# Weight gradients of a memory layer: 16 whole-array product instructions per group in place of 64 on quarters of TensorE

**Profiler page.** The page is one execution under the profiler, slowest core; times in us unless marked ns, Lnnn a source line. Parts: engine busy times, 40 slices in busy tenths (PEclk is TensorE's granted clock), DMA queues, the critical chain, the costliest instruction groups (busy, mean ns, idle before and its releaser), DMA issues.

```text
span 315.9 us, 8955 instructions; the slowest of 8 cores (313.2 to 315.9 us)
## 1 busy us (share of the span) xinstructions
PE 270.6 (86%) x3756; PEld 168.5 (53%) x3756; DVE 209.7 (66%) x487; ACT 181.3 (57%) x343; POOL 43.0 (14%) x65
## 2 busy tenths in 40 slices
PE   1897669999899999787769979998998997999996
PEld 1242236666666666652558455554546563666663
DVE  1336847788888888645798957764465787555663
ACT  1499696666777775226758344667765444433440
POOL 8000300000000000015002011022410212030222
PEclk9999899999999999889987969999999999799999
DMA  6999100000000000000000000000000530143000
GB/s 147 273 295 203 41 3 3 4 4 4 4 4 2 5 4 5 4 0 2 0 0 1 2 0 1 2 0 0 2 2 8 119 82 2 30 123 81 0 15 14
DMA packets 7000, 11.80 MB, mean 37 GB/s; under 512 B 3056, under 2 KB 5776, under 8 KB 6832
## 3 DMA queue, kind: packets, MB, share of 16 engines
q1 hardware_dynamic: 6960, 11.23, 14.7%
HBM read 10.77 MB, written 0.45 MB: 36 GB/s over the span
## 4 chain that ended last, share of the span: by engine, by line
PE 58%; DVE 20%; ACT 9%; issue 8%; DMA 3%; POOL 1%; SPq 1%; DVEq 0%; ACTq 0%
PE P L1158 10%; PE P L782 7%; PE P L727 6%; PE P L1025 5%; PE P L770 5%; PE P L721 4%; PE P L1078 3%; PE P L1171 3%; DVE dz_rows L1618 3%; DMA x1f<-in_patches 3%; PE P L1065 2%; DVE dsum L1581 2%; PE P L1183 2%; PE P L706 2%; ACT pt L1438 2%
## 5 line engine op out<-in xcount | busy, mean ns | idle before, releaser
L1496 ACT ACTIVATE su<-P 128x448 f32<-128x448 f32 (+3 forms) x48 | 23.7, 497 | 39.0 <-PE P L1158 34.1
L1158 PE MATMUL P<-xm,wmh 128*128 128x448 f32 (+3 forms) x96 | 36.4, 381 | 2.9 <-DVE hh L1908 2.7
L1438 ACT ACTIVATE pt<-P 112x672 f32<-112x672 f32 (+3 forms) x44 | 27.3, 644 | 19.5 <-PE P L1065 19.1
L1908 DVE TENSOR_TENSOR hh<-su,P 128x448 f32<-128x448 f32 (+3 forms) x48 | 26.3, 560 | 13.9 <-ACT su L1496 11.4
L1158 PE MATMUL P<-xm,wml 128*128 128x448 f32 (+3 forms) x96 | 33.1, 347 | 0.0
L1025 PE MATMUL P<-kx,qx 128*112 128x336 f32 (+4 forms) x80 | 27.5, 391 | 4.4 <-DVE mx L1763 2.2
L1241 ACT ACTIVATE si<-P,fraw 128x512 f32<-128x512 f32 (+1 forms) x26 | 17.4, 669 | 20.4 <-PE P L721 20.4
L782 PEld LDWEIGHTS P<-dz_rows,xs_rows 64*64 64x64 f32 x768 | 22.2, 139 | 9.2 <-DVE dz_rows L1618 9.2
L1158 PEld LDWEIGHTS P<-xm,wmh 128*128 128x128 f32 (+1 forms) x96 | 17.9, 186 | 16.1 <-issue 5.4
L782 PE MATMUL P<-dz_rows,xs_rows 64*64 64x128 f32 x768 | 25.5, 283 | 0.0
L1065 PE MATMUL P<-qx,kx 128*112 128x336 f32 (+2 forms) x88 | 22.2, 347 | 3.4 <-ACT pt L1438 1.8
(11 more groups left out here) (230 smaller groups left out, 602.9 us busy)
## 6 DMA issues: line engine op xcount, KB each, us to landing
pt<-wts_rows SPq DMA_DIRECT2D x16, 112.0 KB, 3.1
x1f<-in_patches SPq DMA_DIRECT2D x2, 768.0 KB, 11.7
mraw<-in_w SPq DMA_DIRECT2D x2, 724.0 KB, 18.7
pt<-wts_rows SPq DMA_DIRECT2D x16, 84.0 KB, 2.7
x1f<-in_patches SPq DMA_DIRECT2D x1, 832.0 KB, 13.9
con<-in_con SPq DMA_DIRECT2D x1, 734.5 KB, 15.6
rope<-in_rope SPq DMA_DIRECT2D x1, 588.0 KB, 16.7
x1f<-in_patches SPq DMA_DIRECT2D x1, 512.0 KB, 8.4
```

The source lines that it names most:

```text
L1158: last = mm(P[0:m, b + n % 2, 0:width(c)], w[:, o:o + m], xm[j][:, tok_cols(c)], start=(w is wmh), stop=(w is wml))
L1438: nc.scalar.activation(pt[0:TP, (11 * i + n) % 2, 2 * hp:2 * hp + 2, q0:q1], P[0:TP, b:b + 2, unread:unread + q1 - q0], ACT.Exp, scale=flo ...
L1496: nc.scalar.activation(su[0:r, n % 2, 0:w], P[0:r, 2 + n % 2, 0:w], ACT.Silu).then_inc(S["silu_done"], 1)
L1908: V.tensor_tensor(hh[0:r, (8 * j + g) % 4, m % 3, 0:w], su[0:r, m % 2, 0:w], P[0:r, 4 + m % 2, 0:w], ALU.mult).then_inc(S["hh_ready"], 1)
```

**Timings so far.**

| what | value |
|---|---|
| time, median of 3 runs | 319.27 us (318.29 to 338.2) |
| profiled execution: its time, its span on the slowest core | 317.77 us, 315.9 us |
| mean granted TensorE clock of that core | 0.962 |
| PE busy, share of the span, instructions | 270.6 us, 86%, 3756 |
| PEld (weight loads) busy | 168.5 us, 53%, 3756 |
| DVE busy | 209.7 us, 66%, 487 |
| ACT busy | 181.3 us, 57%, 343 |
| gradient products (L782) busy, without the last group's | 25.5 us, 768 instructions |
| their share of the chain that ended last | 7% |

**Task.**

```python
h = tok(x)                                   # (16, 784, 64)
xn = layernorm(h)
keys, values = xn @ Wk, xn @ Wv
alr = sigmoid(xn @ Wlr + blr) * 0.1
def loss_fn(params):                         # two layers: x = x + silu(x @ W + b)
    preds = lmm(*params, keys)
    return sum(mean((preds - values) ** 2, -1) * alr)
gWs, gbs = jax.grad(loss_fn)((Ws, bs))       # the change is in how gWs, gbs are summed over tokens
nWs, nbs = adamw_step(Ws, gWs), adamw_step(bs, gbs)
h = h + lmm(nWs, nbs, xn @ Wq)
h = h + ffn_block(layernorm(h))              # attention, then 8 experts, top 2
```

**Patch.** The four quarter products of a tile of 128 token rows become one product of the whole array: 128 token rows as the contraction, all 128 columns of `xs_rows` as weights, 128 columns of `dz_rows` moving. The sum over both halves of the token rows is then formed in the array, in one PSUM bank; `gparts` shrinks from 256 to 128 columns, and the last addition writes `gsum` directly, so that the separate sum of the two parts goes.

```diff
-        gparts = sb("gparts", [128, 2, 2 * D])
+        gparts = sb("gparts", [128, 2 * D])
...
                 for t in tiles:
-                    for c in halves:
-                        for k, r in enumerate(halves):
-                            ins = mm(P[c, B_DZ + 1 - k, GRAD_AT:GRAD_AT + 2 * D], xs_rows[g % 2][r, t, c],
-                                     rows[r, t, :], start=opens and t == first, stop=closes and t == last)
+                    ins = mm(P[:, B_DZ, GRAD_AT:GRAD_AT + 2 * D], xs_rows[g % 2][:, t, :], rows[:, t, :],
+                             start=opens and t == first, stop=closes and t == last)
                 return ins
...
-                src = P[:, B_DZ:B_DZ + 2, GRAD_AT:GRAD_AT + 2 * D]
+                src, last = P[:, B_DZ, GRAD_AT:GRAD_AT + 2 * D], g == GROUPS - 2
                 if g:
                     dve.wait_ge(S["grad_added"], g)
-                    ins = V.tensor_tensor(gparts[:], gparts[:], src, ALU.add)
+                    ins = V.tensor_tensor(gsum[:] if last else gparts[:], gparts[:], src, ALU.add)
                 else:
                     ins = V.tensor_copy(gparts[:], src)
-                ins.then_inc(S["grad_added"], 1)
+                ins.then_inc(S["gsum_ready" if last else "grad_added"], 1)
...
             add_gradient(GROUPS - 2)
-            dve.wait_ge(S["grad_added"], GROUPS - 1)
-            V.tensor_tensor(gsum[:], gparts[:, 0, :], gparts[:, 1, :], ALU.add).then_inc(S["gsum_ready"], 1)
```

**Outcome.** The edit cost 0.57% of the run time.

The changed kernel takes 321.35 us (median of 8 runs, 320.26 to 323.12) against 319.36 us. The ratio is 1.0057, with a 95% interval of 1.0034 to 1.008: slower by 1.1 to 2.6 us. All ratios here leave out runs in which a die of the chip ran slower throughout; the medians given for the kernel before can contain such runs.

What follows compares the result with a forecast made beforehand. TensorE was taken to bound the gradient loop: 0.14 us spacing plus 0.06 us first load, 0.2 us a group, about 2.3 us in all, less 0.45 us at the end, +1.8 us on some 319: 320.9 us, range 318 to 324.5.

Steps and rivals of the forecast that it cites:

- 0.2 us more per group of tokens: Gradient loop: wider product spacing and longer first load together, 0.2 us a group, about 2.3 us in all.
- the passage from the gradient products to the quarter products behind them: Gradient loop: turning of the next rows follows straight behind the gradient products; no cost was put on it.
- the spacing of the products: Gradient products: 0.115 us apart against about 0.106 us a round; 15 gaps of 9 ns more, 0.14 us a group.
- The exposed first load: Start of each group's gradient products, behind the wait for the weighted rows: the first weight load takes 0.06 us more.
- The gain at the end: Loop's end, VectorE: addition shrinks from 0.42 to about 0.29 us, separate sum of 0.29 us goes; 0.45 us less.
- A gain of 0.15 us a group from hidden loads and cheaper issue: Gradient products: loads hide wholly, fewer instructions shorten issue gaps; with the end about 317 us; no chance of its own.
- A whole-array load that does not overlap its product: Gradient products: no overlap at 128 columns, about 0.1 us more for each of 16, some 19 us; slower by over 2%: 0.10.

Runs made afterwards that it cites:

- the same interleaving: Kernel before, quarter products kept, with four tiles, half of the silu turning, four tiles, the other half: 319.33 us, ratio 0.9999.

**Why the prediction was right, and where its parts were not.**

**The forecast time held, its composition did not.** 320.9 us with a range of 318 to 324.5 was forecast, a little slower within 2%; 321.35 against 319.36 us was measured (ratio 1.0057, 1.0034 to 1.008). The forecast of 0.2 us more per group of tokens held as a sum too: a group's period, from its first gradient product to that of the next group, went from 7.18 to 7.36 us. But that was luck: a term sized 0.10 us too large stood in for most of a term of 0.15 us that the prediction did not have.

**The main cause is a step that the prediction put at nothing: the passage from the gradient products to the quarter products behind them.** These quarter products turn the `silu` values into rows, and the prediction let them follow straight behind. Here a round is what runs side by side: four quarter products, two halves or one whole-array product. Among products of one shape the next weights are loaded while the last products stream: in the kernel before, the first load for the turning starts with the last round of gradient products. Behind products of another shape it waits: with whole-array products it starts 0.20 us after the last one has started. The second round of the turning then stands 0.31 us behind the last gradient round in place of 0.16 us, so each passage costs 0.15 us on the path. It is the shape and not the load's width or the order. With products of 128 rows by 64 columns, whose loads are as narrow as before, the gap stayed, and the period was 7.28 us, 0.10 us above that before (320.48 us). With a second passage out and back in each group, and no product more, the period rose by 0.35 us to 7.72 us (326.01 us, ratio 1.0189). With the same interleaving all in quarters it stayed at 7.18 us (319.33 us, ratio 0.9999). The Trainium skill says in "TensorEngine Tiling (Array Packing)", Tiling Modes, that a change of the tiling mode, unlike one of the tile, drains TensorE. The traces agree: in every run with a change of shape the next load comes only 0.07 or 0.08 us before the recorded end of the last product, against 0.28 or 0.29 us in the runs without.

**The step that was mis-sized: the spacing of the products.** The prediction put whole-array products 0.115 us apart, 9 ns more than a round of quarters, which makes 0.14 us a group. In single records the rounds of the kernel before start 109 ns apart and the whole-array products 112 ns apart: 14 gaps of 2.5 ns are 0.04 us. Both ends of the 9 ns came from averages. The round of quarters was put at 0.106 us from the length of a whole group, less 0.13 us for its first load; but that load delays the second round by only 0.05 us. The whole-array spacing was carried on from a late set of six whole-array products with loads of 112 columns and 64 moving columns, put at 0.108 us apart. In single records their first gap is 147 ns, with an exposed load in it, and the others are 98 ns: the fourth and the fifth, of 262 ns each, take 0.36 us together from 312.02 us on.

That the load's width paces such products was right: 98 ns for 112 columns is 0.875 ns a column, and 128 columns would make 112 ns (an estimate); 112 ns is what the whole-array products and those of 64 rows by 128 columns show. With loads of 64 columns, in quarters or with 128 rows, 128 moving columns come 109 ns apart. So the wide load is the slower of the two by only 2.5 ns.

**The exposed first load was sized rightly.** 0.06 us more was forecast; the second round starts 0.21 us behind the first in place of 0.16 us, 0.05 us more, and loads take 186 to 192 ns in place of 129 to 133 ns. They do so with 64 rows as with 128 (182 to 188 ns), which agrees with the Trainium skill, "TensorE: Matmul & The Clock Gate", Step-by-step: a load's time goes by its columns, not its rows.

**What was given back.** The three parts make 0.05 + 0.04 + 0.15 = 0.24 us a group, and 0.18 us was seen. The likely rest is some 0.05 us of slack in the kernel before: the products behind the turning wait for VectorE's second error term `dz2f`, and there it came last. From the timelines, it ended at 119.41 us and the next load came at 119.48 us; after the change these are 122.79 and 123.05 us. That last size is a difference of the others, and was not isolated by a run. The products of 128 rows by 64 columns agree with it: 0.15 us for the passage, 0.10 us in the period.

**The gain at the end was two thirds of its forecast.** 0.45 us was forecast for the shorter and the missing addition. From the start of the last addition of gradients in the banks to the first product that needs the sum it was 0.80 us (136.73 to 137.53) and is 0.50 us (140.81 to 141.31), so 0.30 us. The rest turned into a wait for the transposes that TensorE works off meanwhile.

**The sum.** At full clock and without the single longer periods told of at the end, the stretch from the first gradient product to the last went from 82.1 to about 84.55 us. Ten periods make 1.85 us of it, and 0.6 us comes from the last two groups, whose products are cut in two by a turning and so have one passage out and back more. Less 0.3 us at the end, 2.1 us are left for the 1.1 to 2.6 us measured.

**Both ways to the other side stayed away.** A gain of 0.15 us a group from hidden loads and cheaper issue would have needed rounds about 10 ns closer than the 109 ns before; in no shape did they come closer than 109 ns. A whole-array load that does not overlap its product would have cost 0.1 us each; they are 112 ns apart with loads of 192 ns.

**What to carry to other kernels.**

Count the passages between tile shapes in TensorE's order of work, not only the products: here each passage out of a shape cost 0.15 us on the path, and one out and back 0.35 us, as much as three products of 128 columns. Four quarter products side by side took 109 ns a round and one whole-array product in their place 112 ns, so joining them gained nothing in TensorE's time, and where the neighbours stayed in quarters it lost at the seams. If the joined form is wanted for what it saves elsewhere, put all of its products in one block. Beginning that block behind a wait that is there anyway may help: behind the wait for `dz_rows` the way in cost 0.05 us, while a passage out and back with no wait cost 0.35 us, which leaves some 0.2 us for the way in (an estimate, as no run had a way in alone). And when a length is divided by its count of products, take out the first gap: here it was 147 ns among gaps of 98 ns.

**What the runs showed of the hardware that was not expected.**

A change in one dimension of the tile is enough to hold the next load back, 128x64 to 64x64 as much as 128x128 to 64x64: 0.20 to 0.21 us from the last round's start to the load in all three.

It works the other way too, and the kernels before and after show it behind the loop. There the gradient products are followed by transposes, whose loads take 112 rows by 128 columns. First the kernel before, then the kernel after (on a core whose clock stayed full):

```profile
135.91 0.69 PE L782 MATMUL P<-end_rows,xs_rows 64*64 64x128 f32 x16
136.54 0.68 PEld L886 LDWEIGHTS P<-con,h_pair 112*128 112x128 f32 x7 [0.17 <-issue]
```

```profile
136.13 0.61 PE L780 MATMUL P<-end_rows,xs_rows 128*128 128x128 f32 x4
136.47 0.73 PEld L884 LDWEIGHTS P<-con,h_pair 112*128 112x128 f32 x7
```

Behind quarters the transposes' load is held back to 0.07 us before the last product's end (in single records). Behind whole-array products it comes 0.27 us before the end, with the last product's start. So the kernel after has a passage more in every group, and this one no longer.

In the kernel before, five of eight cores have a fourth period that is 0.14 to 0.6 us longer than the others. On one of them the chain of waits calls 0.43 us of it issue, with the timeline:

```profile
76.30 0.65 PE L727 MATMUL P<-x1f,w_kw 64*64 64x512 f32 x2 [0.43 <-issue]
```

The interleaved quarter kernel has longer periods too, by 0.05 to 0.34 us on five cores; the kernels with 16 or 32 gradient records per group have none. They made up 0.2 us of the loop before on the mean of the cores, and the change won that back. Whether the number of instructions is the cause, and why the hitch occurs, was not tried.
